# A four-layer transformer chain on one core: second norm made in the quantisation stage, centring and skip terms on TensorE, P times V taken one unit later

## The diff under test

Causal attention: the product with V, the turning of the context and the leaving of bank 6 each come one unit later, and GpSimd copies the V tiles of the next pair one step later. Quantisation: a second norm, with the constants of the state-space norm folded in, is made of the same variance and written to `xb`. State-space stage: the norm of the input is gone; gamma goes into the projection's weights and beta into its bias, once; the skip terms are two matmuls with diagonal matrices into bank 5; twice the input, centred, and the gated result, centred, are added up in PSUM by two matmuls in the place of a sum, an average and a subtraction; the gate product moves into the chunk's own units. Of chunk 0, GpSimd's step-size product now comes before its part of the C rows.

```diff
-CONTEXT_AT = [FIRST_UNIT[st + 1] + 2 for st in range(len(ALL_STEPS))]
+CONTEXT_AT = [FIRST_UNIT[st + 1] + 3 for st in range(len(ALL_STEPS))]
...
-                if st % CHUNKS == 1 and st // CHUNKS + 1 < PAIRS:
+                if st % CHUNKS == 2 and st // CHUNKS + 1 < PAIRS:
                     values(st // CHUNKS + 1)
...
-                if n >= 2 and n % 2 == 0:
-                    before = STEP_OF[n - 2]
-                    attend(before, n - 2 - FIRST_UNIT[before])
+                if n >= 3 and n % 2 == 1:
+                    before = STEP_OF[n - 3]
+                    attend(before, n - 3 - FIRST_UNIT[before])
...
-                if j == 0 and st >= 1:
+                if j == 1 and st >= 1:
                     leave(st - 1)
...
                 act.activation(RS2[:, b, :], RS2[:, b, :], ACT.Exp, scale=-0.5).then_inc(s.rooted2, 1)
+                act.wait_ge(s.x1, b + 1)
+                act.activation(RS[:, b, :], B[b], ACT.Ln, bias=EPS2[:, 0:1], scale=1.0 + 1e-6).then_inc(s.loggedn, 1)
+                act.wait_ge(s.loggedn, b + 1)
+                act.activation(RS[:, b, :], RS[:, b, :], ACT.Exp, scale=-0.5).then_inc(s.rootedn, 1)
...
                 dve.scalar_tensor_tensor(xa(b), A[b], BIASC[:, 0:1], RS2[:, b, :], ALU.add, ALU.mult).then_inc(s.left, 1)
+                dve.wait_ge(s.rootedn, b + 1)
+                dve.scalar_tensor_tensor(xc(b), A[b], BIASC[:, 0:1], RS[:, b, :], ALU.add, ALU.mult).then_inc(s.left, 1)
...
-YGATE, MEAN2, CENTER2, SQUARE2, VAR2, ROOT2, FINAL = 3, 4, 6, 7, 8, 9, 12
-SKIP0, SKIP1, SKIPS, GATED, LOW, DELTA = 19, 21, 23, 31, 30, 27
+YGATE, DOUBLE, CENTER2, SQUARE2, VAR2, ROOT2, FINAL = 3, 3, 5, 6, 8, 9, 12
+GATED, LOW, DELTA = 2, 30, 27
...
-            scale1(0)
-            skip(0, 0)
-            skip(0, 1)
-            skips(0)
-            gate(0)
-            pool.wait_ge(s.gate, 1)
-            low(0)
             delta(0)
             for at in range(-1, ALL_UNITS + 2):
                 b, i = at // UNITS_SSM, at % UNITS_SSM
                 if 0 <= at + 1 < ALL_UNITS:
                     times_b(at + 1)
+                if at == -1:
+                    pool.wait_ge(s.dbu_done, 1)
+                    low(0)
+                if 0 <= b < CHUNKS and i == GATED:
+                    gate(b)
...
-                reach(pe, s.affined, b + 1)
-                pe.matmul(pre("proj", b), WP[:, :], XN[:, :], start=True, stop=True).then_inc(s.pre_done, 1)
+                pe.matmul(pre("proj", b), WPG[:, :], normed(b), start=True, stop=True).then_inc(s.pre_done, 1)
...
-                pe.matmul(pre("mean2", b), c.avg[:, :], ACC[:, :], start=True, stop=True).then_inc(s.pre_done, 1)
+            def double(b):
+                taken("center2", b)
+                pe.matmul(pre("center2", b), CENTER_2[:, :], xa(b), start=True, stop=False)
+
+            def center2(b):
+                reach(pe, s.gated, b + 1)
+                pe.matmul(pre("center2", b), c.center[:, :], ACC[:, :], start=False, stop=True).then_inc(s.pre_done, 1)
...
                 if i == 0:
-                    reach(pe, s.uskip, b + 1)
+                    reach(pe, s.diagonal, 3)
+                    reach(pe, s.soft, 2 * b + 1)
                     reach(pe, s.gated, b)
-                    pe.matmul(y_bank, c.ident[:, :], US[:, 0, :], start=True, stop=False, skip_group_check=True)
+                    for k in range(2):
+                        pe.matmul(y_bank, DIAG[:, k, :], U[:, k, :], start=k == 0, stop=False, skip_group_check=True)
...
+            act.activation(WPG[:, :], WP[:, :], ACT.Identity, scale=VEC[:, 0:1]).then_inc(s.folded, 1)
...
             def square2(b):
-                left_by(act, "mean2", b)
-                act.activation(SQ[:, :], CEN2[:, :], ACT.Square).then_inc(s.sq2, 1)
+                filled("center2", b)
+                act.activation(SQ[:, :], pre("center2", b), ACT.Square).then_inc(s.sq2, 1)
+                act.activation(CEN2[:, :], pre("center2", b), ACT.Copy).then_inc(leaves("center2", b), 1)
...
-            def center1(b):
-                filled("mean1", b)
-                dve.tensor_tensor(CEN1[:, :], xa(b), pre("mean1", b), ALU.subtract).then_inc(leaves("mean1", b), 1)
...
-            def total(b):
-                reach(dve, s.gated, b + 1)
-                dve.scalar_tensor_tensor(ACC[:, :], xa(b), 2.0, ACC[:, :], ALU.mult, ALU.add).then_inc(s.total, 1)
-
-            def center2(b):
-                filled("mean2", b)
-                dve.tensor_tensor(CEN2[:, :], ACC[:, :], pre("mean2", b), ALU.subtract).then_inc(leaves("mean2", b), 1)
```

More of the change, by code:

```diff
@@ L658 @@
 POST_COUNTERS = ("centered w_turned w_kept w_sum o_sum bias_done set ct_turned ct_kept c_done summed squared v_done logged rooted half newton refined "
-                 "x1 clipped low bits unit magic rounded q_done squared2 v2_done logged2 rooted2 left")
+                 "x1 clipped low bits unit magic rounded q_done squared2 v2_done logged2 rooted2 loggedn rootedn left eps")
 def quant_weights(nc, ctx, loaded, w_o, w8, bias, in_scale, w_scale):
@@ L699, in quant_phase @@
         UNIT = sb("UNIT", [P, CH])
+        EPS2 = sb("EPS2", [P, 1])
         s = Counters(nc, ctx, "qz_", POST_COUNTERS)
@@ L710, in xc, with _ @@
             return c.xb[:, 1 + CH * b:1 + CH * (b + 1)]
+        @block.gpsimd
+        def _(pool):
+            pool.memset(EPS2[:, :], 1e-5 * 1e-6).then_inc(s.eps, 1)
         @block.tensor
@@ L797, in root2 @@
                 act.activation(RS2[:, b, :], RS2[:, b, :], ACT.Exp, scale=-0.5).then_inc(s.rooted2, 1)
+                act.wait_ge(s.x1, b + 1)
+                act.activation(RS[:, b, :], B[b], ACT.Ln, bias=EPS2[:, 0:1], scale=1.0 + 1e-6).then_inc(s.loggedn, 1)
+                act.wait_ge(s.loggedn, b + 1)
+                act.activation(RS[:, b, :], RS[:, b, :], ACT.Exp, scale=-0.5).then_inc(s.rootedn, 1)
             act.preload_act_table_set("natural_log_exp_and_others")
+            act.wait_ge(s.eps, 1)
             for b in range(CHUNKS):
@@ L904 @@
 B_AHEAD = 6
[L905 to L910, removed]
+SSM_COUNTERS = ("alog folded biased pre_done pre_left0 pre_left1 pkept sig_e sig_l sig_s sig_done gate "
+                "vabs vexp vlog soft dtkept states bc_rest bc_mid bc_done dx diagonal "
+                "c_done da_done dbu_done scanned carried hc_done y_acc gated sq2 rs2 final")
+PROJ, KPROJ = 9, 10
 BRANCH, KEEPV, SOFT_IN = (11, 12), ((12, 14), (20, 22)), 18
@@ L955, in pre_uses @@
 def pre_uses():
-    first = ["mean1", "var1", "proj", "fc0", "fc1", "dt0", "dt1", "dl0", "dl1", "bc0", "bc1"]
+    first = ["proj", "fc0", "fc1", "dt0", "dt1", "dl0", "dl1", "bc0", "bc1"]
     uses = [(n, 0) for n in first]
     for b in range(CHUNKS):
-        at = [(MEAN1, 0, "mean1", b + 1), (VAR1, 1, "var1", b + 1), (MEAN2, 2, "mean2", b - 1), (PROJ, 3, "proj", b + 1),
-              (VAR2, 4, "var2", b - 1)]
+        at = [(CENTER2, 0, "center2", b - 1), (VAR2, 1, "var2", b - 1), (PROJ, 2, "proj", b + 1)]
         for k in range(2):
@@ L965, in pre_uses @@
         uses += [(n, k) for _, _, n, k in sorted(at) if 0 <= k < (CHUNKS if n in first else CHUNKS - 1)]
-    uses += [("mean2", CHUNKS - 1), ("var2", CHUNKS - 1)]
+    uses += [("center2", CHUNKS - 1), ("var2", CHUNKS - 1)]
     return {u: i for i, u in enumerate(uses)}
@@ L976, in ssm_phase @@
         WP, WU, WX, WBC, WDT, VEC, BX, BBC, AL, SEL = w.tensors
-        CEN1 = sb("CEN1", [P, CH])
+        WPG = sb("WPG", [P, P])
+        PB = sb("PB", [P, 1])
+        CENTER_2 = sb("CENTER_2", [P, P])
+        DIAG = sb("DIAG", [P, 2, P])
         SQ = sb("SQ", [P, CH])
-        RS1 = sb("RS1", [P, CH])
-        XN = sb("XN", [P, CH])
         PJ = sb("PJ", [P, CH])
@@ L990, in ssm_phase @@
         DX = sb("DX", [P, 2, 2, CH])
-        US = sb("US", [P, 2, CH])
         BCF = sb("BCF", [BCROWS, 2, CH])
@@ L1015, in xa, with normed @@
             return c.xa[:, 1 + CH * b:1 + CH * (b + 1)]
+        def normed(b):
+            return c.xb[:, 1 + CH * b:1 + CH * (b + 1)]
         def pre(name, b):
@@ L1052, in _ @@
             pool.memset(HL[:, :], 0.0).then_inc(d.zero, 1)
[L1054 to L1067, removed]
+            pool.tensor_tensor(CENTER_2[:, :], c.center[:, :], c.center[:, :], ALU.add).then_inc(s.diagonal, 1)
+            pool.wait_ge(w.loaded, 16 * len(w.loads))
+            for k in range(2):
+                pool.tensor_tensor(DIAG[:, k, :], c.ident[:, :], VEC[:, 5 + 3 * k:6 + 3 * k].to_broadcast([P, P]),
+                                   ALU.mult).then_inc(s.diagonal, 1)
             def gate(b):
@@ L1105, in _ @@
                     times_b(at + 1)
-                if at >= 0 and b + 1 < CHUNKS:
[L1107 to L1116, removed]
+                if at == -1:
[3 more added lines that the diff above has]
+                    gate(b)
+                if at >= 0 and b + 1 < CHUNKS:
                     if i == LOW:
@@ L1165, in states @@
```

(53 more changed lines are left out.)

## The program it belongs to

```python
def _layernorm(x, axis=-1, eps=1e-05):
    m = jnp.mean(x, axis=axis, keepdims=True)
    v = jnp.var(x, axis=axis, keepdims=True)
    return (x - m) / jnp.sqrt(v + eps)
...
# layer 1, causal attention, 16 heads of 8
scores = jnp.einsum('bqhd,bkhd->bhqk', q, k) * scale
scores = jnp.where(causal, scores, jnp.asarray(-jnp.inf, scores.dtype))
probs = jax.nn.softmax(scores, axis=-1)
ctx = jnp.einsum('bhqk,bkhd->bqhd', probs, v).reshape(b, t, d)
...
# layer 2, one product on inputs quantised to fp8
x_dq = x_q.astype(jnp.float8_e4m3fn).astype(x.dtype) * input_scale
out = jnp.einsum('bsi,oi->bso', x_dq, w_dq) + bias
...
# layer 3, two state-space branches; its own norm has eps=1e-06
skip = inputs
x = _layer_norm(inputs, gamma, beta)
proj = x @ W_proj + b_proj
z = jax.nn.silu(proj)
u1 = jax.nn.softplus(proj @ W_fc + b_fc)
y1 = _ssm(u1, W_x1, b_x1, W_dt1, b_dt1, A_log1, D1)   # ends in: y + u * Dp
u2 = jax.nn.softplus(proj @ W_bc + b_bc)
y2 = _ssm(u2, W_x2, b_x2, W_dt2, b_dt2, A_log2, D2)
return y1 * z + y2 * z + skip
...
x = _layernorm(x + _L0_attn_ref(x, ...))
x = _layernorm(x + _L0_ffn_ref(x, ...))
x = _layernorm(x + _L1_attn_ref(x, ...))
x = _layernorm(x + _L1_ffn_ref(x, ...))
```

## The kernel as it stood

| What | Value |
|---|---|
| time, median of 3 runs (lowest to highest) | 2812.61 us (2811.77 to 2814.84) |
| profiled execution: own time, span | 2812.75 us, 2810.9 us |
| TensorE matmul busy, share of the span | 2580.5 us, 92% |
| VectorE busy | 2181.7 us, 78% |
| ScalarE busy | 1923.0 us, 68% |
| GpSimd busy | 1609.7 us, 57% |
| mean granted TensorE clock | 0.958 of full speed |

### One profiled run, no edit

How to read it: one execution, slowest core, us unless ns; L and a number is a source line. 1 busy time by engine, 2 the same in 40 slices (tenths; PEclk the granted TensorE clock), 3 DMA queues, 4 the chain that set the end, 5 groups by cost and what they waited for, 6 DMA issues and landing times.

```text
span 2810.9 us, 71698 instructions
## 1 busy us (share of the span) xinstructions
PE 2580.5 (92%) x24589; PEld 1617.6 (58%) x24589; DVE 2181.7 (78%) x4487; ACT 1923.0 (68%) x4985; POOL 1609.7 (57%) x1968
## 2 busy tenths in 40 slices
PE   5889888866887699999999999999999999999998
PEld 2333333322322376777777777777777777777774
DVE  3777787546999688888888888888888888888883
ACT  1466666755665477777777777777777777777775
POOL 0000000006777587777777777777777777777771
PEclk6799999977999899999999999999999999999999
DMA  4000102003433221122222222122212222222211
GB/s 151 1 14 14 27 14 53 18 0 110 130 127 128 71 57 51 51 70 56 57 56 71 61 57 55 50 80 56 55 51 70 56 57 56 71 61 57 54 49 30
DMA packets 175272, 165.30 MB, mean 59 GB/s; under 512 B 42486, under 2 KB 149812, under 8 KB 174788
## 3 DMA queue, kind: packets, MB, share of 16 engines
q1 hardware_dynamic: 174916, 160.72, 20.3%
HBM read 63.03 MB, written 8.65 MB: 26 GB/s over the span
## 4 chain that ended last, share of the span: by engine, by line
PE 58%; ACT 6%; issue 2%; DVE 0%; DMA 0%; SPq 0%; POOL 0%; ACTq 0%; POOLq 0%
PE ps L1852 10%; PE ps L1897 7%; PE ps L1842 7%; PE ps L1873 6%; PE ps L1885 6%; PE ps L1858 6%; PE ps L1865 6%; PE ps L1941 2%; PE ps L1938 2%; PE ps L1881 2%; ACT L2109 1%; ACT lo_GT L2109 1%; PE ps L1919 1%; ACT lo_PR L2050 1%; PE ps L1931 1%
## 5 line engine op out<-in xcount | busy, mean ns | idle before, releaser
L1779 POOL TENSOR_TENSOR lo_TB<-lo_TB,lo_A 128x512 f32<-128x512 f32 x384 | 400.3, 1042 | 263.5 <-ACT lo_A L2075 259.2
L1773 POOL TENSOR_TENSOR lo_TB<-lo_TB,lo_RB 128x512 f32<-128x512 f32 x384 | 488.5, 1272 | 1.0 <-DVE lo_TB L2212 1.0
L616 DVE TENSOR_REDUCE ac_PM<-ps 128x1 f32<-128x512 f32 (+3 forms) x640 | 351.4, 605 | 128.2 <-PE ps L474 71.0
L1852 PE MATMUL ps<-lo_W,lo_XS 128*128 128x512 f32 x768 | 395.9, 597 | 20.0 <-DMA lo_W<-in_L_ffn_Wqkv 12.3
L2068 ACT ACTIVATE lo_PTS<-ps 96x512 f32<-96x512 f32 x384 | 227.9, 593 | 256.3 <-PE ps L1865 253.3
L2050 ACT ACTIVATE lo_PR<-ps,lo_NM 128x96 f32<-128x96 f32 x1536 | 396.7, 353 | 2.3 <-DVE lo_NM L2224 2.3
L1783 POOL TENSOR_TENSOR lo_PR<-lo_PR,lo_RI 128x384 f32<-128x384 f32 x384 | 317.3, 826 | 130.3 <-DVE lo_RI L2189 130.1
L597 ACT ACTIVATE ac_PT<-ps 128x1024 f32<-128x1024 f32 (+1 forms) x320 | 275.6, 896 | 147.7 <-PE ps L501 86.0
L2218 DVE TENSOR_REDUCE lo_SS<-lo_SQ 128x8 f32<-128x512 f32 x384 | 260.7, 679 | 56.0 <-ACT lo_SQ L2063 48.7
L1858 PEld LDWEIGHTS ps<-ident,lo_TB 128*128 128x128 f32 x1536 | 192.4, 142 | 193.2 <-issue 176.4
L1897 PE MATMUL ps<-lo_W,lo_XS 128*128 128x256 f32 x768 | 268.7, 431 | 0.0
(11 more groups left out here) (267 smaller groups left out, 5681.3 us busy)
## 6 DMA issues: line engine op xcount, KB each, us to landing
lo_VB<-lo_VT SPq DMA_DIRECT2D x384, 96.0 KB, 2.2
sm_BS<-b_rows SPq DMA_DIRECT2D x128, 256.0 KB, 3.2
lo_VA<-lo_VT SPq DMA_DIRECT2D x384, 64.0 KB, 1.9
lo_VA<-lo_VT SPq DMA_DIRECT2D x384, 32.0 KB, 1.8
lo_XS<-xa SPq DMA_DIRECT2D x192, 32.0 KB, 1.9
lo_W<-in_L_ffn_Wqkv SPq DMA_DIRECT2D x24, 256.0 KB, 2.9
lo_XS<-xb SPq DMA_DIRECT2D x46, 128.0 KB, 2.3
ac_QS<-q_stack SPq DMA_DIRECT2D x16, 224.0 KB
```

Source lines behind the costliest of these rows:

```text
L616: dve.tensor_reduce(PM[:, st % 2, j, i, h:h + 1], bank("p1", k)[:, 0:w], AX.X, ALU.max, negate=True).then_inc(s.p1_maxed, 1)
L1773: pool.tensor_tensor(tb, tb, rb, ALU.add).then_inc(s.rotated, 1)
L1779: pool.tensor_tensor(tb, tb, A[:, g, :].unsqueeze(2).to_broadcast([P, 2 * GH, DH]), ALU.mult).then_inc(s.scaled, 1)
L1852: pe.matmul(c.ps[:, QK_B[par], :], XS[:, j % 2, :], W[:, g, 0:2 * GD], start=True, stop=True).then_inc(s.qk_done, 1)
```

## Timing with the edit

Run time went down by 0.73%.

| | before | after |
|---|---|---|
| time, median (lowest to highest) | 2813.73 us (2811.77 to 2816.69), 4 runs | 2794.75 us (2789.86 to 2797.30), 4 runs |
| profiled execution: own time, span | 2812.75 us, 2810.9 us | 2797.30 us, 2795.4 us |
| mean granted TensorE clock of that execution | 0.958 | 0.957 |
| VectorE busy | 2181.7 us | 2183.3 us |
| GpSimd busy | 1609.7 us | 1594.2 us |

The ratio after to before is 0.9927, with a 95% interval of 0.9916 to 0.9939: 20.5 us less (17.2 to 23.6, each bound times 2813.73). VectorE is as busy as before, although twelve of its operations in the state-space stage are gone and only four new writes were added in the quantisation stage.

The account below looks back on a forecast made before the run. The prediction took VectorE to bound the state-space loop and TensorE to carry attention's time; -10 + 3.5 - 7.5 - 1.5 - 8 + 3 - 1 - 1.5 = -23 us gave 2789.6 us, range 2778 to 2802 us.

Parts of the forecast that it names:

- Attention: Causal attention: taking the product with V one unit later removes two thirds of TensorE's 15.7 us exponential wait, -10 us.
- Quantisation: End of the quantisation stage: two more ScalarE pairs of about 0.65 us each and one VectorE write, +3.5 us.
- The projection starts at once: Start of the state-space stage: projection starts near 613.8 instead of 621.36, after table load and weight folding, -7.5 us.
- The rest of the start: State-space start: GpSimd's subtraction leaves, first scans some 3 us sooner, an extra skip matmul takes most back, -1.5 us.
- The loop: State-space loop, bound by VectorE: fewer VectorE operations, longer PE waits and fewer GpSimd products, together -6 us.
- three operations less on VectorE: State-space loop: VectorE loses the sum (1.27 us), second centring (0.69) and first centring, three times over, -8 us.
- a longer wait for one more skip matmul: Three boundaries after the gating: one more matmul of about 1 us lengthens each PE wait, +3 us.
- fewer GpSimd products: State-space loop: products that GpSimd gives up save perhaps 1 us.
- The end: End of the state-space stage: a sum and a centring leave the serial chain, -1.5 us.
- The way to a slower kernel: Attention: context bank held longer, about 1 us more in each of 32 steps, +32 for -10, some 2832 us; slower: 0.04.

## Review

### Why the prediction was nearly right, and where it was off

The forecast was 2789.6 us, 23 us less than before; measured were 2794.75 us, 20.5 us less by the ratio. The direction and the places were right, and 23 us lie within the interval of 17.2 to 23.6 us; some of that closeness is luck, since the errors of single terms went both ways. The main cause of the outcome: the state-space stage starts its work earlier, and TensorE in attention no longer waits for an exponential. With the attention part alone the kernel took 7.3 us less (ratio 0.9974), with the rest alone 12.1 us less (0.9957); in the rest, the stretch from the end of quantisation to the first product with C is the largest piece, 49.4 us down to 39.2 us, because the projection no longer waits for the stage's own norm. It is also the steadiest: 38.7 to 39.2 us in five profiles with this part of the change, 49.4 us in both without it.

- **Attention, forecast -10 us, from 15.7 us of waiting.** The wait went to 0.0 us. Such a wait is on the path: the late product, made to wait for the exponential just asked for, waited 38.8 us and ended attention 38.5 us later. With this part alone 7.3 us came out, with 4.2 to 10.4 us as the interval; so 10 us are not refuted, but the whole 15.7 us are. Waits before the context and the maxima grew by 5.8 us (4.7 to 7.4 and 6.2 to 9.3), and the time lost to the half clock in this stage went from 8.3 and 11.3 us in the two profiles with the early product to 14.8 to 19.7 us in the six with the late one. I had counted a third of the wait as lost, without a reason for it. These two losses are reasons enough, and together more than the gap; how much of each lay on the path was not measured.
- **Quantisation, forecast +3.5 us.** 38.2 us became 41.5 us, +3.3. It was priced by two more ScalarE pairs in the closing chain. The size is right, its closeness is luck: the stage took 35.3 and 38.2 us in two profiles with one norm and 39.6 to 41.5 us in six with two.
- **The projection starts at once, forecast -7.5 us.** From the last write of quantisation to the keeping of the projection, 12.4 us became 5.0 us: -7.4. Right. The norm's average, centring, square, variance, root and scaling were a chain across four engines in which nothing overlapped, and its matmuls ran at 1.2 GHz (2.05 us for one at the start of the stage, where one of the same shape took 1.02 us in the loop).
- **The rest of the start, forecast -1.5 us.** It was -2.8 us (49.4 to 39.2 is -10.2, less 7.4). The reason given, GpSimd's C rows no longer ahead of its first product, is wrong: with that order put back the first scan came 2.8 us later, but the first product with C only 0.5 us, because VectorE makes it behind its second scan, which in the new order waits for the C rows instead. What shortened the start is that the sigmoid on ScalarE and the gate product on GpSimd no longer stand in front of the C rows: before, they began 2.1 us after their last input was made; with only GpSimd's old order put back, 0.15 us after. That is 1.9 of the 2.8 us, and the new order of GpSimd's work another 0.5 us. The forecast doesn't name this, and that its size is near is luck.
- **The loop: three operations less on VectorE -8 us, a longer wait for one more skip matmul +3, fewer GpSimd products -1, together -6 us; it was -3.6 us.** This is the step that failed: it put the contention between VectorE and GpSimd at nothing. The removed operations were worth 8.5 us (4.4 + 2.1 + 2.0), as forecast.

  Missing was a term of +6.5 us of VectorE's time: nine two-input operations of VectorE met a GpSimd product under way and stood still until it ended (softplus 1.22 to 1.99 us, sigmoid's sum 0.69 to 1.45, rest of the rows 1.33 to 1.99). In the kernel before, GpSimd's skip product waited for softplus's result and so kept out of its way, and at the other two places the product under way was 0.12 and 0.25 us from its end instead of 0.9. With GpSimd made to wait at these three places the nine took 9.3 us instead of 16.3. The loop then took 254.8 us, against 255.5 to 258.0 us in four profiles without that wait, so what the longer operations cost the kernel lies between 0.7 and 3.2 us in these profiles; the rest of their time became waits for TensorE (2.5 us more) and ScalarE (1.7 us). The Trainium skill, "SBUF — State Buffer", section "SBUF: two separate sides", says that a VectorE operation with two SBUF inputs and a GpSimd operation that reads SBUF exclude each other for a whole instruction; the trace agrees (softplus ended 1.08 us after the GpSimd product, having started 0.91 us before that product's end). The rows read for the forecast already held the sign: the sum had a mean of 1270 ns, with 1.46 us inside the loop and 0.69 us for the one outside it, where GpSimd was idle. The forecast took that mean as the price of the operation and did not ask what had doubled it.

  VectorE's wait for TensorE rose by 3.8 us (5.6 to 9.4), near the forecast 3; but in four profiles of the same loop it was 7.5 to 10.0 us, and what decides is TensorE's clock at the head of a chunk: one such wait was 1.21 us at 2.4 GHz and 2.90 us at 1.2 GHz, in the same place. The forecast priced the matmul at one duration. The waits for GpSimd's products inside the loop fell from 4.6 to 1.8 us and one for ScalarE from 1.7 us to nothing; that is more than the forecast 1 us, and it hid part of the miss.
- **The end, forecast -1.5 us.** 10.8 us became 8.7 us, -2.1. Right in kind; the variance's matmul began 0.78 us after TensorE's work before it, where it had been 1.53 us, and also ran in 1.09 us instead of 1.62.
- **The way to a slower kernel**, a context bank held longer for some 1 us in each of 32 steps, did not come: the context's matmuls waited 7.4 us in all instead of 4.7.

### What to carry to other kernels

Work taken off one engine changes when it runs next to another: before an operation on GpSimd is removed, look which of its waits kept it out of the way of VectorE operations with two SBUF inputs, and price those at both durations. A mean of one group that hides two durations (0.69 and 1.46 us) is a question, not a price. A serial chain at the start of a stage, where engines wait for each other one by one, gave back its whole length here when it was folded into the stage before; a wait removed in a pipelined stage gave back less, 7.3 of 15.7 us. Before a change of 2 us in one stage is believed, that stage is compared in several profiles of the same code: here such stages differed by up to 4.5 us.

### What the runs showed of the hardware that was not expected

Putting the same kind of wait (for the newest exponential) at odd units instead of even ones made it 38.8 us instead of 15.7 us, in an order that otherwise computes the same; why is open. Executions of one kernel differ with their granted clock: the changed kernel took 2789.86 us at a mean clock of 0.960 and 2797.30 us at 0.957, and ten executions with the attention part alone went from 2798.47 us at 0.960 to 2809.97 us at 0.955. In attention, where TensorE's matmuls are busy for 91% of the time in the changed kernel, its clock still fell to 1.2 GHz: once after 0.59 us of work in 2 us, and with the attention part alone once after 1.77 us of work in each of two stretches of 2 us. A VectorE operation with two SBUF inputs took as much longer as GpSimd's product under way had left, less some 0.15 us: 1.33 instead of 1.22 us with 0.25 us left, 1.99 instead of 1.22 us with 0.91 us left.
